# Attention and routed experts on one core: 32x32 block transposes on VectorE in place of TensorE transposes

## What was changed

- The sums of a sweep go from PSUM to SBUF by one VectorE transpose, which turns each 32x32 block of a 128x512 tile by itself. The query order in the columns is changed to suit: the query and key projections read their tokens in another order, and the query rows are loaded in 512-byte runs. Sums are then divided and added without TensorE.
- The tokens of the shared expert come from a DRAM copy of the already transposed normalised input (`xnT_rows`), stored once, with no transpose at all. The routed tokens come by SyncE's queue, four loads a unit in runs of 32 channels (128 bytes), and are turned by a VectorE transpose.
- The two TensorE functions for these transposes go, with their waits. GpSimd's normalised rows for the scatter use `y_sb`, and the scatters and the gathers of the last head each wait for a count of score steps. Some scratch moves from `early` to `part_a`.

```diff
@@ sync
+                rows = slot_x[(u - SH) * CH:(u - SH + 1) * CH, :].rearrange("(b r) (t g c) -> g r t b c", r=BL, t=DT, c=BL)
+                for g in range(P // BL):
+                    dst = slot_in[g * BL:(g + 1) * BL, u % 2, :].rearrange("p (t b c) -> p t b c", t=DT, c=BL)
+                    sp.dma_start(dst, rows[g]).then_inc(s_slots[u % 2], 16)
...
+            sp.wait_ge(s_xt, NCH)
+            sp.dma_start(xnT_rows.rearrange("(t p) n -> p t n", p=P), xnT).then_inc(s_xd, 16)
...
                     if u < UNITS:
                         load_down(u)
+                    if SH <= u + 2 < UNITS:
+                        load_slots(u + 2)
@@ tensor
+                    cols = xnT[:, dt, c * QC:(c + 1) * QC]
+                    if j < DT:
+                        cols = cols.rearrange("p (t j r) -> p j t r", t=TPC, j=QCH)
...
-            def turn_output(n):
-                pe.wait_ge(s_osb, n + 1)
-                for t in range(TPC):
-                    last = pe.transpose(bank(F_BANK)[:, t * P:(t + 1) * P], o_sb[:, t * P:(t + 1) * P], ident_sb[:, :])
-                last.then_inc(s_red, 1)
-            def turn_tokens(u):
...
-                for dt in range(DT):
-                    for t in range(TPU):
-                        last = pe.transpose(bank(F_BANK)[:, (dt * TPU + t) * P:(dt * TPU + t + 1) * P],
-                                            slot_in[:, u % 2, t, dt * P:(dt + 1) * P], ident_sb[:, :])
...
                 if i == 0 and u < UNITS:
+                    if u == 0:
+                        pe.wait_ge(s_prc, 1)
+                    else:
+                        pe.wait_ge(s_prod, 3 * u)
                     pe.wait_ge(s_w13, u + 1)
                     pe.wait_ge(s_xboth, u + 1)
...
-                    if i == 7 and u % 2 == 0:
-                        pe.wait_ge(s_prod, 3 * u + 2)
-                        turn_output(h * 2 - 1 + (u // 2) % 2)
-                    if i == UNIT_STEPS - 1 and u + 1 < UNITS:
-                        pe.wait_ge(s_prod, 3 * u + 3)
-                        turn_tokens(u + 1)
@@ gpsimd
+                        pool.wait_ge(s_scores, (H - 1) * GH + 8 + 3 * (TOP * (c * TPC + t) + k) // 2)
                         nc.gpsimd.indirect_dma_start(
                             out=got[b][:, t, k, :], out_offset=None, in_=slot_y,
@@ vector
             def take_output(n):
                 dve.wait_ge(s_pv, n + 1)
-                V.tensor_copy(o_sb[:, :], bank(O_BANK)).then_inc(s_osb, 1)
+                V.transpose(o_t[:, :, :].rearrange("p b d -> p (b d)"), bank(O_BANK)).then_inc(s_osb, 1)
...
+            def turn_tokens(u):
+                dve.wait_ge(s_slots[u % 2], 16 * ROW_LOADS * ((u - SH) // 2 + 1))
+                V.transpose(x_t[:, :], slot_in[:, u % 2, :]).then_inc(s_tt, 1)
+
             def tokens_hi(u):
-                dve.wait_ge(s_T, u + 1)
-                V.tensor_copy(x_hi[:, :], bank(F_BANK)).then_inc(s_xhi, 1)
+                if u < SH:
+                    dve.wait_ge(s_xin[u % 2], 16 * (u // 2 + 1))
+                else:
+                    dve.wait_ge(s_tt, u - SH + 1)
+                dve.wait_ge(s_ab, 6 * u)
+                V.tensor_copy(x_hi[:, :], slot_in[:, u % 2, :] if u < SH else x_t[:, :]).then_inc(s_xhi, 1)
...
                     if real:
                         down_hi(u)
                         down_lo(u)
+                    if SH <= u + 1 < UNITS:
+                        turn_tokens(u + 1)
+                    if real:
                         gate(u, 2)
```

More of the change, by code:

```diff
@@ L45 @@
 HEAD_K = 4 * 16
-HEAD0_Q = 10 * 16
-HEAD_Q = 8 * 16
+HEAD_Q = 16 * 16
 TOP = 2
@@ L56 @@
 TANH_LAG = 3
+BL = 32
+NB_ = QC // BL
+ROW_LOADS = 4
 W13 = 2 * DT * F
@@ L93, in layer_program @@
         qshift_parts = nc.dram_tensor("qshift_parts", (NP_, H, T), f32, kind="Internal").ap()
+        xnT_rows = nc.dram_tensor("xnT_rows", (D, T), f32, kind="Internal").ap()
         slot_x = nc.dram_tensor("slot_x", (ST * CH, D), f32, kind="Internal").ap()
@@ L119, in layer_program @@
         tile_slot = sb("tile_slot", [1, ST], i32)
-        rec = sb("rec", [P, TPC, QCH], f32)
-        o_n = sb("o_n", [P, TPC, QCH, HD], f32)
+        rec = sb("rec", [P, NB_], f32)
+        o_n = sb("o_n", [P, NB_, HD], f32)
         kmax = sb("kmax", [P, 4], f32)
@@ L136, in layer_program @@
         v_head = sb("v_head", [P, NT, VW], f32)
-        o_sb = sb("o_sb", [P, QC], f32)
+        o_t = sb("o_t", [P, NB_, BL], f32)
         with ExitStack() as stage:
             early = stage.enter_context(nc.sbuf_tensor("early", [P, DT * T], f32))
-            part_a = stage.enter_context(nc.sbuf_tensor("part_a", [P, NP_ * NJ * QC], f32r))
+            part_a = stage.enter_context(nc.sbuf_tensor("part_a", [P, NP_ * NJ * QC], f32))
         w13_hi = [sb(f"w13_hi{b}", [P, 2, DT, F], f32r) for b in range(2)]
@@ L155, in layer_program @@
         w2_raw = sb("w2_raw", [P, 3, D], f32)
-        slot_in = sb("slot_in", [P, 2, TPU, D], f32)
+        slot_in = sb("slot_in", [P, 2, DT * CH], f32)
+        x_t = sb("x_t", [P, DT * CH], f32)
         got = [early[:, b * TPC * TOP * D:(b + 1) * TPC * TOP * D].rearrange("p (t k n) -> p t k n", t=TPC, k=TOP) for b in range(GB)]
@@ L169, in layer_program @@
         part = [buf.rearrange("p (s j n) -> p s j n", s=NP_, j=NJ)
[L170 to L175, removed]
+                for buf in (part_a[:, :].bitcast(f32r), vflat[:, 0:NP_ * NJ * QC].bitcast(f32r))]
+        rt = part_a[:, 0:7 * NT * E].rearrange("p (a t e) -> p a t e", a=7, t=NT)
+        chosen = part_a[:, 1792:1792 + NT * E].rearrange("p (t e) -> p t e", t=NT)
+        ranks = part_a[:, 2048:2048 + 2 * NT * E].rearrange("p (a t e) -> p a t e", a=2, t=NT)
+        nmax = part_a[:, 2560:2560 + NT * H].rearrange("p (t h) -> p t h", t=NT)
+        zeros = part_a[:, 3072:3072 + TPU * D]
         PS = ctx.enter_context(nc.psum_tensor("PS", [P, 8 * QC], f32))
@@ L251, in layer_program @@
         s_pre = sem("s_pre")
+        s_xd = sem("s_xd")
+        s_tt = sem("s_tt")
+        s_ot = sem("s_ot")
         s_prc = sem("s_prc")
@@ L257, in layer_program @@
         s_scat = [sem("s_scat0"), sem("s_scat1")]
-        s_T = sem("s_T")
+        s_slots = [sem("s_slots0"), sem("s_slots1")]
+        s_xs = [sem("s_xs0"), sem("s_xs1")]
         s_yc = sem("s_yc")
@@ L322, in _ @@
             sp.dma_start(steps_sb[:, :], steps_c.partition_broadcast(P)).then_inc(s_const2, 16)
[L324 to L332, removed]
+            q_cols = qk_parts.rearrange("s p (w c i r n) -> s p w c i r n", w=2, c=QCH, i=2, r=2)
+            shift_cols = qshift_parts.rearrange("s h (w c i r n) -> s h w c i r n", w=2, c=QCH, i=2, r=2)
             def load_k_chunk(n):
@@ L344, in load_q_rows @@
                 for r in range(2):
[L345 to L348, removed]
+                    for i in range(2):
+                        dst = q_ring[r * HALF:r * HALF + ROWS, sweep, i * QC:(i + 1) * QC].bitcast(f32)
+                        for s in range(2):
+                            sp.dma_start(dst[s * HD:(s + 1) * HD], q_cols[s, ds(h * HD, HD), sweep, :, i, r, :]).then_inc(s_q[sweep], 16)
+                        sp.dma_start(dst[SHIFT + NP_:ROWS], q_cols[0, ds(h * HD, HD), sweep, :, i, r, :]).then_inc(s_q[sweep], 16)
             def load_q_shift(h, sweep):
                 for r in range(2):
-                    dst = q_ring[r * HALF + SHIFT:r * HALF + SHIFT + NP_, sweep, :].bitcast(f32).rearrange("p (i n) -> p i n", i=2)
-                    sp.dma_start(dst, shift_cols[:, ds(h, 1), sweep, :, r, :].rearrange("s h i n -> (s h) i n")).then_inc(s_q[sweep], 16)
+                    for i in range(2):
+                        dst = q_ring[r * HALF + SHIFT:r * HALF + SHIFT + NP_, sweep, i * QC:(i + 1) * QC].bitcast(f32)
+                        sp.dma_start(dst, shift_cols[:, ds(h, 1), sweep, :, i, r, :].rearrange("s h c n -> (s h) c n")).then_inc(s_q[sweep], 16)
             def load_k_rows(h, i):
@@ L371, in _ @@
                     load_k_chunk(c - 1)
-                    load_q_chunk(c - 1)
+                if c == QCH:
+                    load_q_rows(0, 0)
             sp.wait_ge(s_store[part_of(NCH - 1)], stored(NCH - 1))
             load_k_chunk(NCH - 1)
-            load_q_chunk(NCH - 1)
             for s in range(NP_):
@@ L404, in _ @@
             load_q_shift(0, 0)
+            load_q_rows(0, 1)
             load_q_shift(0, 1)
+            sp.wait_ge(s_xt, NCH)
+            sp.dma_start(xnT_rows.rearrange("(t p) n -> p t n", p=P), xnT).then_inc(s_xd, 16)
             sp.wait_ge(s_zero, 1)
@@ L438, in load_down, with load_slots @@
                 sp.dma_start(w2_raw[FT[2]:FT[2] + 1, 2, :], b2[ds(slot, 1), :]).then_inc(s_w2r, 16)
+            def load_slots(u):
+                sp.wait_ge(s_xboth, u - 1)
+                if u == SH:
+                    for half in range(2):
+                        sp.wait_ge(s_scat[half], 16 * TPU * TOP * SH // 2)
```

(94 more changed lines are left out.)

## The program it belongs to

```python
xn = _layernorm(x)
q, k, v = xn @ Wq.T, xn @ Wk.T, xn @ Wv.T              # 16 heads of 16 channels
attn = softmax(einsum('bqhd,bkhd->bhqk', q, k) / sqrt(256))
out  = einsum('bhqk,bkhd->bqhd', attn, v)              # (4096, 256)

scores = softmax(xn @ gate_w.T)                        # 8 experts
_, idx = top_k(scores + gate_b, 2)                     # rw: the scores of the two, else 0
h  = silu((xn @ w1[e] + b1[e]) * (xn @ w3[e] + b3[e])) # 256 -> 352, each expert e
oe = h @ w2[e] + b2[e]
y  = einsum('te,ted->td', rw, oe) + shared_expert(xn)
return x + out + y
```

## Where the time went without the edit

| | before |
|---|---|
| median of three runs | 2299.87 us |
| profiled execution, its own time | 2299.64 us |
| its span in the trace | 2297.8 us |
| TensorE (PE) busy | 2260.4 us, 98% of the span |
| ScalarE (ACT) busy | 2025.0 us, 88% |
| VectorE (DVE) busy | 790.7 us, 34% |
| chain that ended last | PE 93%, ACT 6% |
| all DMA packets | 116127, of these 22552 under 512 B |

### Profiler output for the unedited kernel

One profiled execution on the slowest core, in us unless ns is written; L12 is line 12 of the kernel. 1 busy time (PEld: TensorE's weight loads), 2 busy tenths in 40 slices (PEclk: granted clock), 3 DMA queues, 4 the chain that ended last, 5 costly groups with the idle time before them and its releaser, 6 DMA issues.

```text
span 2297.8 us, 38346 instructions
## 1 busy us (share of the span) xinstructions
PE 2260.4 (98%) x15962; PEld 997.0 (43%) x15966; DVE 790.7 (34%) x1475; ACT 2025.0 (88%) x2209; POOL 246.7 (11%) x265
## 2 busy tenths in 40 slices
PE   7999999999999999999999999999999999999998
PEld 3622344444444444444444444444444444444322
DVE  6331233333333333333333333333333333333122
ACT  4489989988889988888988988988889988988997
POOL 1011212212211000000000000000000000000261
PEclk9999999999999999999999999999999999999999
DMA  7551213212212212212212212212212212211232
GB/s 238 198 202 44 76 54 94 71 56 80 81 61 71 65 44 75 71 47 80 64 54 67 78 55 66 76 49 75 71 48 80 64 54 67 78 55 45 63 103 92
DMA packets 116127, 178.89 MB, mean 78 GB/s; under 512 B 22552, under 2 KB 79471, under 8 KB 115951
## 3 DMA queue, kind: packets, MB, share of 16 engines
q1 hardware_dynamic: 102286, 134.97, 18.8%
q0 software_dynamic: 13664, 41.43, 5.4%
HBM read 126.01 MB, written 50.33 MB: 77 GB/s over the span
## 4 chain that ended last, share of the span: by engine, by line
PE 93%; ACT 6%; DVE 0%; issue 0%; DMA 0%; ACTq 0%; DVEq 0%
PE PS L605 39%; PE PS L592 28%; PE PS L636 13%; PE PS L647 6%; ACT probs L816 5%; PE PS L500 3%; PE PS L627 2%; PE PS L537 1%; PE PS L616 1%; PE PS L492 0%; PE PS L510 0%; DMA resid<-in_x 0%; DVE ln_t L927 0%; DVE stats L922 0%; DVE probs L946 0%
## 5 line engine op out<-in xcount | busy, mean ns | idle before, releaser
L816 ACT ACTIVATE probs<-PS 128x1024 f32<-128x1024 f32 x2048 | 1935.0, 1065 | 197.4 <-PE PS L592 189.1
L605 PE MATMUL PS<-probs,v_head 128*32 128x512 f32 x8192 | 999.2, 600 | 1.0 <-ACT probs L816 0.8
L592 PE MATMUL PS<-q_ring,k_stack 50*128 50x512 f32 x4096 | 777.5, 453 | 11.0 <-ACT probs L816 5.6
L592 PEld LDWEIGHTS PS<-q_ring,k_stack 50*128 50x128 f32 x4096 | 318.7, 184 | 593.0 <-ACT probs L816 524.3
L605 PEld LDWEIGHTS PS<-probs,v_head 128*32 128x32 f32 x8192 | 207.2, 109 | 443.7 <-issue 440.5
L1144 DVE SCALAR_TENSOR_TENSOR prod<-PS,bias_sb,gate_in 128x256 f32<-128x256 f32 x165 | 79.6, 482 | 515.1 <-PE PS L636 515.1
L636 PE MATMUL PS<-x_hi,w_hi 128*128 128x256 f32 (+1 forms) x660 | 217.6, 330 | 0.0
L1138 DVE TENSOR_SCALAR gate_in<-PS,bias_sb 128x256 f32<-128x256 f32 x165 | 79.6, 483 | 339.3 <-PE PS L636 339.3
L636 PE MATMUL PS<-x_lo,w_hi 128*128 128x256 f32 (+1 forms) x660 | 186.2, 282 | 0.0
L636 PE MATMUL PS<-x_hi,w_lo 128*128 128x256 f32 (+1 forms) x660 | 185.2, 281 | 0.0
L636 PEld LDWEIGHTS PS<-x_hi,w_hi 128*128 128x128 f32 (+1 forms) x660 | 117.8, 178 | 120.8 <-issue 120.8
(11 more groups left out here) (129 smaller groups left out, 1168.0 us busy)
## 6 DMA issues: line engine op xcount, KB each, us to landing
w_raw<-in_w SPq DMA_DIRECT2D x110, 352.0 KB, 3.5
k_stack<-qk_parts SPq DMA_DIRECT2D x120, 128.0 KB
w_raw<-in_w SPq DMA_DIRECT2D x55, 256.0 KB
q_ring<-qk_parts SPq DMA_DIRECT2D x188, 64.0 KB
slot_x<-early SPq DMA_DIRECT2D x39, 256.0 KB, 2.3
slot_in<-slot_x POOLq DMA_DIRECT2D x39, 256.0 KB, 3.8
slot_y<-y_sb POOLq DMA_DIRECT2D x39, 256.0 KB, 2.5
k_stack<-qk_parts SPq DMA_DIRECT2D x136, 64.0 KB
```

The costliest lines, as they stand in the source:

```text
L592: last = pe.matmul(bank(2 * score_buffer(turn, g) + r), k_stack[rows, kt * P:(kt + 1) * P], q_ring[rows, sweep, i * QC:(i + 1) * QC], star ...
L605: last = pe.matmul(bank(O_BANK)[VW * j:VW * (j + 1), :], v_head[:, kt, :], probs[:, slot, (j % 2) * QC:(j % 2 + 1) * QC], start=(kt == 0), ...
L816: nc.scalar.activation(probs[:, prob_slot(g), :], bank(2 * score_buffer(h, g), 2), ACT.Exp, scale=ENERGY_SCALE).then_inc(s_exp, 1)
```

## A guess before measuring

The prediction took TensorE to set the pace in the mixed heads, with ScalarE as the next floor. Its sum: 2300 - 52 (transposes) - 1 (tail) + 4 (given back) = 2251 us, range 2238 to 2280.

## Timing with the edit

The edit saved 2.1% of the run time.

The kernel after takes 2251.04 us (median of 8 runs, 2250.3 to 2252.02) against 2300.56 us for the kernel before (median of 8 runs taken with them): a ratio of 0.9786, 95% interval 0.9776 to 0.9797, so 2.1% less time. The profiled execution has a span of 2249.2 us.

A forecast was written before the change was run, and what follows sets the result against it.

The forecast's parts named there:

- TensorE bounds the mixed heads, and what leaves its program leaves the time: Mixed stretch: TensorE busy all 140.00 us, so time taken out comes off the end until ScalarE's floor, 125.88 us.
- 82 groups at 0.63 us, 52 us: Heads 1 to 14: 54 token and 28 output turns leave TensorE, each shortening its step by 0.63 us, 52 us together.
- The output transposes cost the same as the token transposes: Mixed heads: output transposes are four matmuls of the same shape as the token transposes, so also 0.63 us a step.
- The turns of the plain heads are worth little: Plain heads: ScalarE leads there, so removing their turns gains little; only the last, on the tail, gives about 1 us.
- VectorE's transposes hide: Routed units: an added 128x512 VectorE transpose, estimated at 0.69 us, should hide, as VectorE is about two thirds idle.
- The tokens no longer wait for TensorE, and are ready about 1 us ahead: Routed units: product, cast and subtraction should end about 1 us before the next unit's first matmul, itself 0.63 us sooner.
- The tail gives about 1 us: End of the kernel: the last plain-head turn lies on the tail, and removing it gives about 1 us.
- 4 us given back where tanh and the shorter steps meet: Places where ScalarE's tanh and the shorter steps now meet: an allowance of 4 us added back to the time.
- The way to slower, late loads in 128-byte runs: 39 routed units: late loads stall VectorE and TensorE 2 us each; with slow transposes, about 2350 us; slower had chance 0.08.

## Afterwards

### Why the prediction was right, and in which step it was not

The measured cause: the change takes 82 groups of four transposes out of TensorE's program in the fourteen mixed heads, where TensorE sets the pace. With idle transposes of the same size put back in those heads, behind the value sums, and all else of the change left in, the kernel took 2298.93 us against 2300.5 us for the kernel before. The time fell to 2251.04 us, where 2251 us was predicted.

- **TensorE bounds the mixed heads, and what leaves its program leaves the time.** Right. It was busy in all of a 140 us stretch before and after. ScalarE, the next limit, rose from 125.88 to 129.47 us of the 140 and did not become one.
- **82 groups at 0.63 us, 52 us.** Right, as the length of the whole step was read. Between the first and last tanh, which hold 53 token turns and 27 output turns, the time fell by 51.9 us, 0.65 us each. Put back as idle work the same group cost 0.43 us behind feed-forward matmuls, 0.58 us behind value sums and 0.79 us between two score pairs, so a price from the transposes' durations, 0.27 us each, would have missed. The Trainium skill, TensorE: Matmul & The Clock Gate, Part 4: PE-mode transpose, gives about 275 ns for one 128x128 bf16 transpose inside a kernel; the trace agrees for a single one in f32, 273 ns. Four in a row would be 1.1 us by that, as an estimate, and no run here shows such a price: the four overlap, and the value sums start 0.59 us behind the first of them.
- **The output transposes cost the same as the token transposes.** Right: a step with output transposes took 3.16 us before, one with token transposes 3.15 us, and both take 2.52 us after, like a step that never had a transpose.
- **The turns of the plain heads are worth little.** Right: from the first scores to the first tanh the time fell by 1.4 us, of which the two mixed groups there make 1.3 us.
- **VectorE's transposes hide.** Right. Each takes 0.70 us (tokens, from SBUF) or 0.72 us (sums, from PSUM), as estimated at 0.69 us; the token transpose has 1.30 us of idle time behind it, and with every transpose done twice the kernel took only 2253.47 us, with no change in the mixed heads. The Trainium skill, VectorE: DVE Perf Modes, The three transpose paths, has VectorE somewhat faster than TensorE for a 128x128 bf16 transpose (311 against 390 ns). No run here has that size and type: in f32 VectorE's 0.70 us for 128x512 is no faster than the four on TensorE (0.43 to 0.79 us). The gain is that it runs on an engine with idle time.
- **The tokens no longer wait for TensorE, and are ready about 1 us ahead.** Right, and a little more: ready 1.47 us ahead of the next unit's first matmul, in every unit but the first, which has far more time.
- **The tail gives about 1 us.** Right in kind: 0.7 us less behind the last tanh. The one-by-one release of the last head's gathers gives none of it; without it the kernel took 2251.45 us.
- **4 us given back where tanh and the shorter steps meet.** This step failed. Nothing was given back there: the stretch from first to last tanh kept the full 51.9 us. What was given back came at the start, in a place that the prediction didn't look at. The change stores the transposed input to DRAM, 4 MB, just as TensorE passes from the projections to its first scores, and the wait in that passage grew from 5.3 to 9.9 us. That wait lies in a branch of TensorE's program. With that store put behind the first four score groups the wait was 5.3 us again and the kernel took 2246.52 us. That the two sizes were alike, 4 us guessed and 4.5 us measured, is chance, and it is why the forecast met the time so closely.
- **The way to slower, late loads in 128-byte runs.** It did not come about. The four loads of a unit are issued about 50 us ahead of their use (724.4 and 775.6 us for the first), and one lands 2.4 us after issue in the median and 3.7 us at most. The Trainium skill, DMA: Bandwidth & Descriptors, Specifications, asks for at least 512 B in a transfer to reach line rate; packets under 512 B did rise from 22552 to 107815, but VectorE's token transposes never wait for them.

### What to carry to other kernels

When one engine is busy without a gap, price what leaves it by the step with and without it, from start to start, and not by the durations of the instructions; where the instruction stands among others is part of its price. Moving work to an engine with idle time pays in full only if its results are ready ahead of their use, so look for the idle time behind it and double it to see how much room is left. A large transfer that a change adds is better placed away from the step into a new part of the program, where here an engine that used none of its data stood still while it ran.

### What the runs showed of the hardware that was not expected

The same four TensorE transposes of 128x128 in f32 cost 0.43 us behind feed-forward matmuls of 128 rows, 0.58 us between value sums (weights of 32 columns) and scores (50 rows), and 0.79 us when they split a run of four score matmuls. And a single 4 MB store, which had 99.8% of the DMA engines' time between 117 and 122 us, held TensorE up for 4.6 us, in a branch and the load of its flag, although it waits for no data of that store.
